# A fused attention and FP4 feed-forward kernel: a new instruction order on all engines, the last hidden tile in two steps, and half of the first norm on ScalarE

## The chip, the cores and the metric

The kernel runs on one core of a Trainium2 chip. The metric is the device time of one execution in microseconds. Before the change it is 207.05 us (median of 3 runs, 206.84 to 207.06). The five engines have names in the code and in the profile: TensorE is PE (its weight loads are PEld), VectorE is DVE, ScalarE is ACT, GpSimd is POOL and SyncE is SP.

## The reference

One pre-norm transformer layer without a mask, 2048 rows of 128 columns, float32:

```python
def _layernorm(x, axis=-1, eps=1e-05):
    return (x - mean) / sqrt(var + eps)

q, k, v = x @ Wq.T + bq, x @ Wk.T + bk, x @ Wv.T + bv
qk = q @ k.T
theta = 0.5 + 0.2 * sigmoid(qk) + 0.15 * tanh(qk) + 0.1 * relu(qk)
attn = softmax(theta)
out = (attn @ v) @ Wo.T + bo

def fp4_quant_dequant(x):            # blocks of 16 along the last axis
    scale = max(max(abs(block)) / 6.0, 1e-12)
    return nearest_of_grid(abs(block / scale)) * sign(block) * scale   # grid 0 .5 1 1.5 2 3 4 6

x = x + attention(layernorm(x))
gate, y = fp4(h) @ fp4(w_gate).T, fp4(h) @ fp4(w_up).T    # h = layernorm(x); 352 outputs each
x = x + fp4(silu(gate) * y) @ fp4(w_down).T
```

## The kernel before

The 2048 rows are 16 tiles of 128 rows. Everything stays on chip; x is read once and each result tile is written once.

**Head.** The first norm works on pairs of tiles. `statistics` (DVE, L729 to L734), a power of -0.5 on POOL (`inverse_deviations`, L297), then the normalized rows either on DVE (`normalize`, L747) or on ACT (`normalize`, L436, which needs the small product `shift` of L740). `NORM_ACT` says which pairs go to ACT. PE transposes the rows (L1271), makes keys and queries (L1287) and the values with the output weight folded in (`value_rows`, L1308). The FFN weights are quantized on DVE, ACT and POOL as well; `multiply_gate_up` (POOL, L315) ends that, and `gate_up_transposes` (PE, L1317) turns them.

**Attention of tile i.** `scores_half(i, h)` (PE, L1344) makes 1024 scores for 128 rows in two PSUM banks; two halves fill banks 0 to 3. ACT makes two tanh (L473, L476) and a relu in place (`rectify`, L479). DVE sums the two tanh (`tanh_sum`, L822) and adds the relu with a running maximum (`theta`, L835), which frees the PSUM half: the same half of tile i+1 waits for it. DVE subtracts the maximum (`below_maximum`, L842), PE transposes in four groups (`transposes`, L1351), ACT takes the exponential (L485), and PE multiplies by the values (`values`, L1363). DVE divides and adds the residual.

**FFN.** A quantization step n works on up to 480 columns: 128 of the normed rows of tile n and 352 of the hidden rows of tile n-2 (`STEPS`). Its stages are `row_maxima`, `row_scales`, `row_inverses` (DVE, L899, L907, L913), `scaled_rows` (POOL, L336), `magnitudes` (ACT, L508), `round_up` and `round_off` (DVE, L918, L924), `fp4_rows` (POOL, L344), `ffn_transposes` (PE, L1402) and `evacuate_ffn` (ACT, L518). Then PE makes `gate` (L1374), `up` (L1382) and `down` (L1392). ACT takes a tanh of the gate (`half_tanh`, L491), DVE finishes it (`gate_tanh`, L881; `times_up`, L890), and `result` (DVE, L943) adds the product of `down` to the residual, after which SP stores the tile. At the end the steps are split: step 15 is hidden 13, step 16 is rows 15, step 17 is hidden 14, step 18 is hidden 15. In the steps of `LATE` DVE does what POOL does elsewhere (L930, L938).

**Order.** There is no scheduler. Each engine runs a list of calls written out by hand, and semaphores make it wait for the others; what stands later in a list cannot pass what waits. `claim` makes PE wait until the last reader of a PSUM bank is through. `idle_products` (L1411) multiplies the identity by itself and is used by nobody. With `ffn_transposes(n)` the number n is a step; with `gate`, `up`, `down`, `result` it is a tile.

## Time and profile before

| | |
|---|---|
| median of 3 runs | 207.05 us (206.84 to 207.06) |
| the profiled execution | 207.02 us |
| its span | 205.0 us, so 2.0 us lie around it |
| PE | 196.7 us busy (96%) |
| DVE | 188.8 us busy (92%) |
| ACT | 162.7 us busy (79%) |
| POOL | 68.6 us busy (33%) |
| chain that ended last | PE 76%, DVE 14%, issue 3%, ACT 3%, DMA 2%, POOL 1% |

Instructions of one engine overlap a little, so the time that one takes from its engine is the distance to the next start when the engine is never idle, and not its own duration. The chain that ended last is followed back from the last instruction to what released each step. The granted clock of PE is given as a share of 2.4 GHz.

### The profile page before, as it was taken

What the parts mean: (1) busy time and instruction counts of PE and PEld (TensorE: products, weight loads), DVE (VectorE), ACT (ScalarE), POOL (GpSimd) and SP (SyncE); (2) the same over time, 40 slices, a digit from 0 to 9 for tenths busy, and PEclk for the clock granted to TensorE, in tenths of its full rate; (3) what the DMA queues carried; (4) which work ended last, traced back from release to release, by engine and by line L of the source; (5) the groups of instructions that cost most, each with busy time, mean ns of one, the idle gap of its engine ahead of it and who ended that gap; (6) DMA issues with size and microseconds to landing.
All of it is one profiled execution on the core that took longest, in us unless ns stands there. A gap on an engine that the chain in (4) does not pass through costs nothing.

```text
span 205.0 us, 4039 instructions
## 1 busy us (share of the span) xinstructions
PE 196.7 (96%) x1370; PEld 159.1 (78%) x1370; DVE 188.8 (92%) x436; ACT 162.7 (79%) x244; POOL 68.6 (33%) x89
## 2 busy tenths in 40 slices
PE   7899989999999999999999999999999999999794
PEld 7845668687888887787878888878787879897683
DVE  0999999999999999999999999999999999989781
...
DMA packets 4921, 3.21 MB, mean 16 GB/s; under 512 B 870, under 2 KB 4390, under 8 KB 4902
## 3 DMA queue, kind: packets, MB, share of 16 engines
...
q8 instruction: 11, 0.18, 0.4%
q14 instruction: 8, 0.07, 0.1%
HBM read 1.92 MB, written 1.05 MB: 14 GB/s over the span
## 4 chain that ended last, share of the span: by engine, by line
PE 76%; DVE 14%; issue 3%; ACT 3%; DMA 2%; POOL 1%; DVEq 0%; ACTq 0%; POOLq 0%
PE ps L1363 25%; PE ps L1344 19%; PE ps L1351 13%; PE ps L1392 5%; PE ps L1374 4%; PE ps L1382 3%; PE ps L1402 3%; DMA x_sb<-in_L_attn_x_dram 2%; PE ps L1287 2%; DVE xn L747 1%; DVE ub L835 1%; DVE stats L729 1%; DVE qsc L899 1%; PE ps L1308 1%; ACT ps L479 1%
## 5 line engine op out<-in xcount | busy, mean ns | idle before, releaser
L1363 PE MATMUL ps<-vo,probT 128*128 128x129 f32 x512 | 67.7, 275 | 0.0
L1363 PEld LDWEIGHTS ps<-vo,probT 128*128 128x128 f32 x512 | 63.5, 192 | 4.0 <-issue 0.7
L485 ACT ACTIVATE probT<-ps 128x512 f32<-128x512 f32 x64 | 38.1, 609 | 7.8 <-PE ps L1351 7.3
L822 DVE SCALAR_TENSOR_TENSOR th<-th 128x1024 f32<-128x1024 f32 x32 | 39.0, 1217 | 0.1
L1351 PE MATMUL ps<-ident,ub 128*128 128x128 f32 x256 | 36.8, 273 | 0.3 <-ACT probT L485 0.3
L473 ACT ACTIVATE th<-ps 128x1024 f32<-128x1024 f32 x32 | 33.1, 1036 | 2.1 <-PE ps L1344 2.0
L336 POOL TENSOR_TENSOR qv<-qsrc,qsc 128x480 f32<-128x480 f32 (+2 forms) x17 | 16.4, 965 | 54.9 <-DVE qsc L913 54.9
L1351 PEld LDWEIGHTS ps<-ident,ub 128*128 128x128 f32 x256 | 30.0, 141 | 4.9 <-issue 0.5
L479 ACT ACTIVATE ps<-ps 128x1024 f32<-128x1024 f32 x32 | 33.6, 1050 | 0.0
L476 ACT ACTIVATE th<-ps 128x1024 f32<-128x1024 f32 x32 | 33.3, 1042 | 0.0
L331 POOL TENSOR_TENSOR rs<-ve,minus_half 128x1 f32<-128x1 f32 x16 | 14.0, 877 | 31.1 <-DVE ve L869 31.1
L344 POOL TENSOR_TENSOR qdst<-qv,qsc 128x480 f32<-128x480 f32 (+2 forms) x17 | 16.4, 967 | 22.7 <-DVE qv L924 22.7
L835 DVE CUSTOM_DVE_ANT_0 ub<-ps,th,rmax 128x1024 f32<-128x1024 f32 x16 | 20.4, 1278 | 0.2
L835 DVE CUSTOM_DVE_ANT_0 ub<-ps,th 128x1024 f32<-128x1024 f32 x16 | 19.4, 1213 | 0.4 <-ACT ps L479 0.2
L1344 PE MATMUL ps<-kT_hi,qT_hi 128*128 128x512 f16 x64 | 19.1, 379 | 0.7 <-DVE rmax L835 0.7
L842 DVE TENSOR_SCALAR ub<-ub,rmax 128x2048 f32<-128x2048 f32 x15 | 19.2, 1280 | 0.1
L1344 PE MATMUL ps<-kT_hi,qT_lo 128*128 128x512 f16 x64 | 19.0, 379 | 0.0
L1344 PE MATMUL ps<-kT_lo,qT_hi 128*128 128x512 f16 x64 | 19.0, 379 | 0.0
L1411 PE MATMUL ps<-ident 128*128 128x128 f32 x104 | 15.4, 309 | 1.5 <-POOL ident L287 1.5
L1411 PEld LDWEIGHTS ps<-ident 128*128 128x128 f32 x104 | 14.8, 224 | 1.9 <-POOL ident L287 1.5
L518 ACT COPY ffT<-ps 128x512 f32<-128x512 f32 (+2 forms) x19 | 10.1, 534 | 7.5 <-PE ps L1402 7.5
L508 ACT ACTIVATE qm<-qv 128x480 f32<-128x480 f32 (+2 forms) x19 | 10.3, 541 | 6.4 <-POOL qv L336 3.4
...
## 6 DMA issues: line engine op xcount, KB each, us to landing
...
```

The lines of the kernel that those rows point to most:

```text
L336: nc.gpsimd.tensor_tensor(blocks(qv[:, n % 2, c]), blocks(qsrc[:, n % 2, c]), over(scales_of(n)[:, 2, :]), ALU.mult).then_inc(s_v, 1)
L473: nc.scalar.activation(th1[:, i % 2, half(h)], scores[h], ACT.Tanh, scale=0.5)
L476: nc.scalar.activation(th2[:, i % 2, half(h)], scores[h], ACT.Tanh).then_inc(s_tanh[h], 1)
L479: nc.scalar.activation(scores[h], scores[h], ACT.Relu).then_inc(s_relu[h], 1)
L485: nc.scalar.activation(probT[:, i % 2, bank_cols(g)], ps[:, b, :], ACT.Exp, scale=0.1).then_inc(s_exp[g], 1)
L822: nc.vector.scalar_tensor_tensor(out=t, in0=th2[:, i % 2, half(h)], scalar=1.5, in1=t, op0=ALU.mult, op1=ALU.add).then_inc(s_sum[h], 1)
L835: nc.vector.tensor_tensor_reduce(out=ub[:, i % 2, half(h)], in0=scores[h], in1=th1[:, i % 2, half(h)], scale=1.0, scalar=start, op0=ALU.ad ...
L842: nc.vector.tensor_scalar(t, t, rmax[:, i % 2, 1:2], None, ALU.subtract).then_inc(s_below, 1)
L1344: ins = nc.tensor.matmul(scores[h][:, c], q[:, cols], k[:, kc], start=first, stop=last)
L1351: ins = nc.tensor.transpose(ps[:, b, (t % 4) * P:(t % 4 + 1) * P], ub[:, i % 2, t * P:(t + 1) * P], ident[:, :])
L1363: ins = nc.tensor.matmul(ps_pv, probT[:, i % 2, t * P:(t + 1) * P], vo[:, t, 0:VC], start=t == 0, stop=t == NT - 1)
L1411: nc.tensor.matmul(ps[:, b, 0:P], ident[:, :], ident[:, :], start=True, stop=True)
```

## The change

Three parts. (1) `NORM_ACT` holds pairs 1, 3, 5 and 7 instead of 5 and 7. (2) The hidden rows of tile 15 are two steps, 18 with columns 0 to 255 and 19 with columns 256 to 351; `times_up(15)`, all stages of quantization, and `down(15)` exist once for each part, and DVE does both multiplications of both. (3) The lists of all four engines are in another order, `down` runs closer behind its step, and the idle products are 19 + 4 + 3 + 2 + 3 + 7 + 3 = 41 instead of 19 + 7 + 2 + 9 + 2 + 9 + 2 + 2 = 52.

```diff
-    LATE = (NT, NT + 2)
-    STEPS += [(None, NT - 3), (NT - 1, None), (None, NT - 2), (None, NT - 1)]
-    NORM_ACT = (5, 7)
+    LATE = (NT, NT + 2, NT + 3)
+    STEPS += [(None, NT - 3), (NT - 1, None), (None, NT - 2), (None, NT - 1), (None, NT - 1)]
+    PARTS = {len(STEPS) - 2: (0, 2), len(STEPS) - 1: (2, 3)}
+    NORM_ACT = (1, 3, 5, 7)
...
+        def chunks(n):
+            return PARTS.get(n, (0, 3)) if has_hidden(n) else (0, 0)
+        def steps_of_hidden(i):
+            return [n for n, (r, h) in enumerate(STEPS) if h == i]
...
         def quant_cols(n):
-            return slice(0 if has_rows(n) else D, QC if has_hidden(n) else D)
+            first, last = chunks(n)
+            return slice(0 if has_rows(n) else D + first * P, min(D + last * P, QC))
...
-            def times_up(i):
+            def times_up(i, part=0):
...
+                c = slice(chunks(n)[0] * P, min(chunks(n)[1] * P, INNER))
+                nc.vector.scalar_tensor_tensor(out=qsrc[:, n % 2, D + c.start:D + c.stop], in0=ga[:, c], scalar=0.5,
+                                               in1=ps_up[:, c], op0=ALU.mult, op1=ALU.mult).then_inc(s_h, 1)
...
-            def down(i):
+            def down(i, part=0):
...
-                for t in range(3):
+                for t in range(*chunks(n)):
...
-                ins.then_inc(s_dn, 1)
+                if chunks(n)[1] == 3:
+                    ins.then_inc(s_dn, 1)
```

PE, the place of `scores_half(1, 1)`, before. L1308 is `value_rows(3)`, L1411 the idle products, L1344 the scores, L1351 and L1317 the transposes of probabilities and of the gate weight, L1363 `values(0, 0)`.

```order
L1308 MATMUL ps<-wvoT,xnT 128x128 x4
L1411 MATMUL ps<-ident 128x128 x7
L1344 MATMUL ps<-kT_hi,qT_hi 128x512 x2
L1344 MATMUL ps<-kT_lo,qT_hi 128x512 x2
L1344 MATMUL ps<-kT_hi,qT_lo 128x512 x2
L1351 MATMUL ps<-ident,ub 128x128 x4
L1317 MATMUL ps<-ident,wgu_q 128x88 x4
L1351 MATMUL ps<-ident,ub 128x128 x4
L1363 MATMUL ps<-vo,probT 128x129 x4
L1351 MATMUL ps<-ident,ub 128x128 x4
```

The same place now, where the same lines are L1430, L1334, L1325, L1361, L1368 and L1380.

```order
L1430 MATMUL ps<-ident 128x128 x4
L1334 MATMUL ps<-ident,wgu_q 128x88 x4
L1325 MATMUL ps<-wvoT,xnT 128x128 x4
L1361 MATMUL ps<-kT_hi,qT_hi 128x512 x2
L1361 MATMUL ps<-kT_lo,qT_hi 128x512 x2
L1361 MATMUL ps<-kT_hi,qT_lo 128x512 x2
L1368 MATMUL ps<-ident,ub 128x128 x12
L1380 MATMUL ps<-vo,probT 128x129 x4
```

The weight transposes moved ahead of `value_rows(3)` and of the scores, and three groups of probability transposes stand in a row.

PE behind `values(15, 3)`, before: L1392 is `down`, L1402 `ffn_transposes`, L1374 and L1382 `gate` and `up`. The rows go from `down(9)` to `ffn_transposes(15)`.

```order
L1392 MATMUL ps<-wdT,ffT 128x128 x3
L1402 MATMUL ps<-ident,qdst 128x128 x4
L1392 MATMUL ps<-wdT,ffT 128x128 x3
L1374 MATMUL ps<-wguT,ffT 128x352
L1382 MATMUL ps<-wguT,ffT 128x352
L1411 MATMUL ps<-ident 128x128 x2
L1402 MATMUL ps<-ident,qdst 128x128 x4
L1392 MATMUL ps<-wdT,ffT 128x128 x3
L1374 MATMUL ps<-wguT,ffT 128x352
L1382 MATMUL ps<-wguT,ffT 128x352
L1411 MATMUL ps<-ident 128x128 x9
L1402 MATMUL ps<-ident,qdst 128x128 x3
```

Now (L1421 `ffn_transposes`, L1410 `down`, L1391 and L1399 `gate` and `up`), from `ffn_transposes(13)` to `ffn_transposes(15)` and `(16)`, which make one row.

```order
L1421 MATMUL ps<-ident,qdst 128x128 x4
L1410 MATMUL ps<-wdT,ffT 128x128 x3
L1391 MATMUL ps<-wguT,ffT 128x352
L1410 MATMUL ps<-wdT,ffT 128x128 x3
L1399 MATMUL ps<-wguT,ffT 128x352
L1430 MATMUL ps<-ident 128x128 x3
L1421 MATMUL ps<-ident,qdst 128x128 x4
L1430 MATMUL ps<-ident 128x128 x2
L1391 MATMUL ps<-wguT,ffT 128x352
L1399 MATMUL ps<-wguT,ffT 128x352
L1410 MATMUL ps<-wdT,ffT 128x128 x3
L1430 MATMUL ps<-ident 128x128 x3
L1421 MATMUL ps<-ident,qdst 128x128 x4
```

`down(9)` went ahead of `values(15, 0)`, and `down(12)` went ahead of `ffn_transposes(15)`.

DVE from `gate_tanh(15)` to the end, before (lines as in the section on the kernel).

```order
L881 SCALAR_TENSOR_TENSOR ga<-tg,ps 128x352
L890 SCALAR_TENSOR_TENSOR qsrc<-ga,ps 128x352
L899 TENSOR_REDUCE qsc<-qsrc 128x22
L907 TENSOR_SCALAR qsc<-qsc 128x22
L913 RECIPROCAL qsc<-qsc 128x22
L930 TENSOR_TENSOR qv<-qsrc,qsc 128x352
L943 TENSOR_TENSOR xbo<-ps,xbo 128x128
L918 SCALAR_TENSOR_TENSOR qv<-qm,qv 128x352
L924 SCALAR_TENSOR_TENSOR qv<-qm,qv 128x352
L938 TENSOR_TENSOR qdst<-qv,qsc 128x352
L943 TENSOR_TENSOR xbo<-ps,xbo 128x128 x2
```

Now, the first 12 of 21 instructions from the same call on (L892 `gate_tanh`, L930 and L936 `round_up` and `round_off` of step 17, L902 `times_up`, L911, L919, L925 the scales, L942 `scaled_rows`).

```order
L892 SCALAR_TENSOR_TENSOR ga<-tg,ps 128x352
L930 SCALAR_TENSOR_TENSOR qv<-qm,qv 128x352
L902 SCALAR_TENSOR_TENSOR qsrc<-ga,ps 128x256
L936 SCALAR_TENSOR_TENSOR qv<-qm,qv 128x352
L911 TENSOR_REDUCE qsc<-qsrc 128x16
L902 SCALAR_TENSOR_TENSOR qsrc<-ga,ps 128x96
L919 TENSOR_SCALAR qsc<-qsc 128x16
L911 TENSOR_REDUCE qsc<-qsrc 128x6
L925 RECIPROCAL qsc<-qsc 128x16
L919 TENSOR_SCALAR qsc<-qsc 128x6
L942 TENSOR_TENSOR qv<-qsrc,qsc 128x256
L925 RECIPROCAL qsc<-qsc 128x6
```

The rounding of step 17 now stands behind `gate_tanh(15)`, and the stages of the two parts alternate. Behind these rows come `result(13)`, `scaled_rows(19)`, then `round_up`, `round_off` and `fp4_rows` of step 18, `round_up` and `round_off` of step 19, `result(14)`, `fp4_rows(19)` and `result(15)`.

## Rows read from the trace of the kernel before

**Rows 1.** Page, part 1: busy us (share of the span) and instructions.
```profile
PE 196.7 (96%) x1370; PEld 159.1 (78%) x1370; DVE 188.8 (92%) x436; ACT 162.7 (79%) x244; POOL 68.6 (33%) x89
```

**Rows 2.** Stretches: length, busy time by engine, granted clock, DMA share, GB/s.
```profile
4.72:28.44 23.72, 21.67 (x124) 14.96 (x124) 22.76 (x78) 17.39 (x28) 12.90 (x16) 1.00 0.18 56
28.44:182.41 153.97, 153.56 (x1110) 125.55 (x1110) 150.28 (x315) 137.65 (x201) 49.22 (x58) 1.00 0.02 5
182.41:205.00 22.59, 18.23 (x124) 15.35 (x124) 15.74 (x45) 6.23 (x14) 5.54 (x7) 0.99 0.08 24
```

**Rows 3.** Timeline of PE, head: start, us, instruction, count, idle before.
```profile
25.15 1.05 PE L1308 MATMUL ps<-wvoT,xnT 128*128 128x128 f32 x8
...
28.44 0.60 PE L1344 MATMUL ps<-kT_hi,qT_hi 128*128 128x512 f16 x2 [0.67 <-DVE rmax L835]
...
30.32 0.47 PE L1317 MATMUL ps<-ident,wgu_q 88*128 88x88 f32 x4
```

**Rows 4.** Timeline of DVE, head.
```profile
9.17 0.60 DVE L747 TENSOR_SCALAR xn<-x_sb,mv,rstd 128x128 f32<-128x128 f32 x2
...
13.13 0.15 DVE L740 SCALAR_TENSOR_TENSOR nmr<-mv,rstd 128x2 f32<-128x2 f32 x1
...
27.10 1.27 DVE L835 CUSTOM_DVE_ANT_0 ub<-ps,th,rmax 128x1024 f32<-128x1024 f32 x1
...
30.76 0.28 DVE L782 RECIPROCAL wd_s<-wd_s 128x22 f32<-128x22 f32 x1
```

**Rows 5.** Timeline of ACT, head.
```profile
13.32 0.88 ACT L436 ACTIVATE xn<-x_sb,nmr,rstd 128x128 f32<-128x128 f32 x2 [0.15 <-DVE nmr L740]
...
25.73 1.02 ACT L479 ACTIVATE ps<-ps 128x1024 f32<-128x1024 f32 x1
```

**Rows 6.** Timeline of POOL, head.
```profile
25.35 2.08 POOL L315 TENSOR_TENSOR wgu_q<-wgu_q,wgu_s 88x512 f32<-88x512 f32 x1 [2.22 <-DVE wgu_q L789]
```

**Rows 7.** Timeline of PE, middle.
```profile
78.29 1.04 PE L1351 MATMUL ps<-ident,ub 128*128 128x128 f32 x8
79.58 0.66 PE L1351 MATMUL ps<-ident,ub 128*128 128x128 f32 x4 [0.25 <-ACT probT L485]
...
150.90 0.83 PE L1392 MATMUL ps<-wdT,ffT 128*128 128x128 f32 x6
151.57 0.60 PE L1351 MATMUL ps<-ident,ub 128*128 128x128 f32 x4
```

**Rows 8.** Timeline of PE, tail.
```profile
192.20 0.52 PE L1402 MATMUL ps<-ident,qdst 128*128 128x128 f32 x3 [0.84 <-POOL qdst L344]
...
193.29 0.33 PE L1402 MATMUL ps<-ident,qdst 128*128 128x128 f32 x1
194.06 0.83 PE L1374 MATMUL ps<-wguT,ffT 128*128 128x352 f32 x2 [0.45 <-ACT ffT L518]
...
201.69 0.91 PE L1392 MATMUL ps<-wdT,ffT 128*128 128x128 f32 x6 [0.21 <-ACT ffT L518]
```

**Rows 9.** Timeline of DVE, tail.
```profile
188.38 0.71 DVE L907 TENSOR_SCALAR qsc<-qsc 128x8 f32<-128x8 f32 x1
...
190.68 0.52 DVE L924 SCALAR_TENSOR_TENSOR qv<-qm,qv 128x352 f32<-128x352 f32 x1
191.11 0.51 DVE L890 SCALAR_TENSOR_TENSOR qsrc<-ga,ps 128x352 f32<-128x352 f32 x1
...
192.09 0.28 DVE L924 SCALAR_TENSOR_TENSOR qv<-qm,qv 128x128 f32<-128x128 f32 x1
192.29 0.17 DVE L907 TENSOR_SCALAR qsc<-qsc 128x22 f32<-128x22 f32 x1
...
195.43 0.52 DVE L881 SCALAR_TENSOR_TENSOR ga<-tg,ps 128x352 f32<-128x352 f32 x1
195.98 0.52 DVE L890 SCALAR_TENSOR_TENSOR qsrc<-ga,ps 128x352 f32<-128x352 f32 x1
...
202.63 0.29 DVE L943 TENSOR_TENSOR xbo<-ps,xbo 128x128 f32<-128x128 f32 x1 [2.07 <-PE ps L1392]
```

**Rows 10.** Timeline of POOL, tail.
```profile
188.28 0.79 POOL L336 TENSOR_TENSOR qv<-qsrc,qsc 128x352 f32<-128x352 f32 x1 [1.38 <-DVE qsc L913]
```

More of the change, by code:

```diff
@@ L1060, in _ @@
+            theta(5, 1)
+            normalize2(3)
+            below_maximum(5)
+            row_maxima(3)
+            tanh_sum(6, 0)
+            row_scales(3)
+            inverse_denominator(4)
+            row_inverses(3)
+            gate_tanh(2)
+            for j in range(6, 10):
                 theta(j, 0)
-                row_inverses(j - 3)
-                inverse_denominator(j - 2)
-                gate_tanh(j - 4)
+                times_up(j - 4)
                 residual(j - 2)
-                times_up(j - 4)
+                round_up(j - 3)
@@ L1066, in _ @@
                 statistics2(j - 2)
+                round_off(j - 3)
                 tanh_sum(j, 1)
                 aggregate2(j - 2)
[L1069 to L1080 removed]
+                result(j - 6)
+                variance_eps2(j - 2)
```

557 lines of the change are left out of this document (275 added, 282 removed).

## The prediction

> **What bounds the kernel now.** I read the page first: PE is busy for 96% of the span and DVE for 92% [rows 1], so no single engine leaves much, and an average does not say where it is left. The stretches say it [rows 2]. They are cut at two points of the timeline: 28.44, where PE starts `scores_half(1, 1)` behind its last wait of the head [rows 3], and 182.41, where the last `values` are through. Before 28.44 DVE is the fullest (22.76 of 23.72 us from the first statistics on), PE has waits and idle products. Between them PE is busy for 153.56 of 153.97 us. Behind 182.41 nobody is full: 22.6 us in which every engine waits for another, DVE at 15.7 and PE at 18.2 with idle products in it. The granted clock is 1.00, 1.00 and 0.99, so PE runs at 2.4 GHz throughout. From this follows how an order can pay: in the middle only by taking PE's own waits or its work away, in the head by starting `scores_half(1, 1)` earlier, in the tail by a shorter chain.
>
> The sum is made against the profiled execution, 207.02 us, of which 205.0 is its span. The median of the runs is 207.05, so a change of the span is taken over as it is. Three points carry it: the start of `scores_half(1, 1)`, the end of `values(15, 3)`, and from there `gate(15)` and the last addition on DVE.
>
> **Head: `scores_half(1, 1)`, now at 28.44.** It waits for `theta(0, 1)`, which starts at 27.10 and ends near 28.37 [rows 3, 4]. DVE loses two normalized pairs, 0.51 us each by the distance from 9.17 to the next start (0.60 less the overlap of 0.09), and gets two `shift` of 0.07 (0.15 less 0.08): -0.88. A reciprocal of 22 columns (0.28, some 0.22 of the queue) moves ahead: +0.22 [rows 4]. On DVE alone `theta(0, 1)` would be 0.66 us earlier, and PE could start near 27.8. Two things stand against it. ACT gets the two pairs, 0.88 us each (0.78 net) [rows 5], ahead of the very evacuations that DVE and PE wait for, and `rectify(0, 1)` ends at 26.75 already, only 0.35 before `theta(0, 1)` starts. Following the two lists in step, I find the last key projection 0.9 us later out of ACT than now, and the tanh and relu of tile 0 half of that later. And PE has got `gate_up_transposes(0)` and `value_rows(3)` ahead of `scores_half(1, 1)`. The transposes need `multiply_gate_up(0)`, which POOL starts at 25.35 and ends at 27.43 [rows 6] behind roundings on DVE that come at the same time as now. Then 27.43 + 0.1 for the semaphore + 0.30 for the transposes (0.47 less an overlap of 0.17 [rows 3]) + 0.90 for eight matmuls of `value_rows` at 0.112 (1.05 less the overlap of 0.15 [rows 3]) = 28.73. So the start moves by +0.3, and the 0.3 us of transposes are no longer behind it: 0. Bounds: if the POOL multiplication comes as much earlier as DVE alone would allow, -0.9; if ACT's 1.56 us all land in the path, +1.5. I take 0, because the POOL row is the nearest wait.
>
> **Middle.** PE is packed, so its work counts one for one. `down(9)` comes into it, 0.67 us from 150.90 to 151.57 [rows 7]: +0.67. At 78.29 eight transposes take 0.87 us at 0.109 each, and the next start only at 79.58, behind an exponential that must empty the bank: 0.42 lost [rows 7]. In the new loop `values` stand between such groups: -0.42. Against that, `transposes(0, 0)`, `(0, 1)` and `(0, 2)` now stand in a row, and the third needs the exponential of the first, for which the weight transposes filled in before: +0.2 (bounds 0 and 0.4 by the stall just named). `round_down` moves ahead of `tanh_sum(2, 0)`, about 1.0 us of DVE, and PE has `values(1, 0)` (0.9 us) moved ahead of the scores that wait for it, so I count nothing; without that cover it would be 1.0. I followed one turn of the new loop (tiles 6 to 9): PE needs 10.19 us, DVE 10.05, and the waits of PE for `theta`, for `gate_tanh` and for the exponentials each keep 0.4 us or more of room. The last `values` then end at 182.41 + 0.67 - 0.42 + 0.2 - 0.2 (two gaps of 0.1 near 39 us, where a projection waited for a bank that is now free earlier) = 182.66, a delay of 0.25, bounded by -0.7 and +1.0 without the head.
>
> **Tail up to `gate(15)`, now at 194.06 [rows 8].** It needs step 16, the rows of tile 15. Their `normalize2(15)` still comes behind `fp4_rows(14)` on POOL, in an order that has not changed, so it keeps its time (bounds 0 and +0.3 for the later `values`). From there to `fp4_rows(16)` DVE had among others `row_maxima(17)`, `row_scales(17)` and `row_inverses(17)` in the way. These now stand behind: 0.43 (the distance 190.68 to 191.11 for 352 columns [rows 9]) and two small ones of at most 0.2 each (192.09 to 192.29 for a small one) = -0.83. `round_off(15)` moves ahead of `gate_tanh(14)` and `round_up(16)`, 0.43 + 0.20 = 0.63, so `ffn_transposes(15)`, which waited 0.84 us for POOL [rows 8], starts that much earlier too, and `down(12)` (0.67), which stood between it and `ffn_transposes(16)`, stands ahead of both, where PE has only idle products. Both gates open together; with the delayed middle and one more tenth from the smaller lock stall below I take -0.95: `gate(15)` at 193.1. Bounds -1.4 and 0.
>
> **Tail behind `gate(15)`, the split.** Now 8.57 us from 194.06 to the addition at 202.63, of which 1.37 to `gate_tanh(15)` at 195.43 and 7.20 behind it. On DVE 352 columns cost 0.43 in a row of independent instructions and 0.55 when the next needs the last (195.43 to 195.98); 128 columns cost 0.20 [rows 9]. That is 1.03 ns per column and 0.07 fixed: 256 columns 0.33, 96 columns 0.17, and 0.12 more where one waits for the other. From `gate_tanh(15)` on, in us: `round_up(17)` 0.5, `times_up` of the first part 0.95, `round_off(17)` 1.25, maxima(18) 1.7, `times_up` of the second 2.0, `row_scales(18)` 2.25. Here `fp4_rows(17)` of POOL, released at 1.8, runs for 0.79, and this instruction waits for it. I read that from 188.38: a `row_scales` over 8 numbers takes 0.71 us and ends with the POOL instruction that began at 188.28 [rows 9, 10], where one over 22 numbers takes 0.17. So scales(18) ends near 2.65, inverses and scales of 19 run to 3.1, `scaled_rows(18)` 3.1, `scaled_rows(19)` 3.8 behind `result(13)`, ACT meanwhile, `round_up(18)` 4.1, `round_off(18)` 4.55, `fp4_rows(18)` 5.0, `round_up(19)` 5.35, `round_off(19)` 5.6, `result(14)` 5.75, `fp4_rows(19)` 5.95, one transpose 6.3, 0.77 to the product as from 193.29 to 194.06 for 128 columns [rows 8] 7.05, and the product's 0.94 to the addition (201.69 to 202.63) less four of six matmuls at 0.11, 0.5: 7.55. The split alone, with the rounding of step 17 put into it, so costs 0.35 more than before; it hides waits, but pays eight more instructions, and the last part is not started until the first is through. Bounds: -0.4 without the lock stall and with `round_up(17)` in time, +1.0 if `magnitudes(17)`, now behind `half_tanh(15)` on ACT, holds DVE.
>
> The page "SBUF — State Buffer" of the Trainium skill, section "SBUF: two separate sides", says that the port pair shared by VectorE and GpSimd is an exclusive lock for the whole instruction, also against a VectorE instruction with two operands in SBUF. By that rule `row_scales(18)` waits as worked out. The page "VectorE: DVE Perf Modes", section on the TRN2 errata, says that every small instruction pays a fixed latency and advises tiles of at least 512 elements; by it the split loses, which is the sign of my +0.35.
>
> **The sum.** -0.95 up to `gate(15)` (the middle's +0.25 is in it) and +0.35 - 0.1 for the first microsecond behind the gate, in which ACT is free at once: -0.7. 207.02 - 0.7 = 206.3.
>
> **The rivals.**
> The head pays too. DVE was the fullest engine there, and 0.88 us leave it. If DVE and not ACT or POOL sets the pace, the head gives -0.9 and the tail -0.7 with half of the lock stall gone: 207.0 - 1.7 = 205.3. For it speaks DVE's busy share in the head [rows 2]; against it that `rectify(0, 1)` is only 0.35 us ahead.
> The tail's gain is eaten. The middle is packed in both kernels, and some 1,100 matmuls in a new order with 1.5% of room on DVE need only two new waits such as the one at 79.58. Each costs 0.42: 206.3 + 0.7 = 207.0.
> ScalarE becomes the bound of the head, and the kernel is slower. Its two pairs of `normalize`, 1.56 us, stand ahead of the first weight evacuation and of `evacuate_rows(1)`, and each later stage on ACT is behind them. It decides once `rectify(0, 1)` comes more than 0.35 us + 0.3 us later than now; then `theta(0, 1)`, the scores and the packed 154 us behind move with it. At 1.5 us of delay: 207.02 + 1.5 - 0.7 = 207.8. For it speaks the sum of ACT's work; against it that ACT is idle for 6.3 of the 23.7 us of the head [rows 2].
>
> **How the numbers follow.** What a measurement can tell is about 0.2%, 0.4 us: faster is under 206.64, slower over 207.46. My forecast holds 0.44, the paying head 0.18, the eaten gain 0.18, the slower head (and other waits of its size) 0.20. A part of the forecast's own spread reaches over 206.64, about as much as the eaten gain gives below it: faster 0.62, same 0.19, slower 0.19. The range leaves out 0.1 at each side: 205.0 to 207.8; that of the forecast alone is 205.7 to 206.8.
>
> **What would show it.** In the new profile: PE's `scores_half(1, 1)` at 28.4 to 28.8 with a wait for POOL in front of the weight transposes (right), or near 27.8 (the head pays), or over 29.5 behind ACT (slower). The stretch from there to the last `values` at 153.9 to 154.3 us (right), over 154.8 (eaten). From the last `values` to `gate(15)` 10.4 us instead of 11.65. From `gate_tanh(15)` to the last addition 7.4 to 7.7 us, with a `row_scales` of 16 numbers that takes over 0.3 us beside POOL. I am wrong if the middle changes by more than 0.8 us either way, or if PE's granted clock falls in the tail, where eleven idle products less stand: none of the rows shows that clock below 0.99 in a stretch, so I give it nothing.

## The result: 207.7 us, slower, and where the 0.65 us come from

Over 8 runs each, the changed kernel takes 207.69 us (207.37 to 207.83) and the kernel before 207.04 us (206.84 to 207.20). The ratio is 1.0031, 95% interval 1.0021 to 1.0042. The forecast was 206.3 us and faster: wrong in sign, though inside its range. The profiled execution took 207.58 us with a span of 205.7 us, 0.7 more than before.

The page of the changed kernel, part 1, busy us (share of the span) and instructions, answers to [rows 1]:

```profile
PE 194.6 (95%) x1348; PEld 156.9 (76%) x1348; DVE 189.8 (92%) x442; ACT 164.4 (80%) x250; POOL 69.4 (34%) x89
```

PE has 2.1 us less to do, 22 matmuls, which are the eleven idle products that are gone, and the kernel is slower: the busy shares say nothing about it. The stretches, cut at the same two events as in [rows 2], do (changed kernel; the columns are those of that group):

```profile
4.72:29.56 24.84, 21.52 (x123) 14.52 (x123) 24.02 (x77) 20.27 (x33) 13.86 (x20) 1.00 0.18 52
29.56:183.54 153.98, 153.71 (x1114) 126.52 (x1111) 149.26 (x313) 136.04 (x200) 48.96 (x53) 1.00 0.02 5
183.54:205.70 22.16, 16.17 (x103) 12.68 (x102) 16.34 (x54) 6.60 (x16) 5.67 (x7) 0.96 0.07 21
```

| stretch | before | after | measured | forecast |
|---|---|---|---|---|
| start to `scores_half(1, 1)` | 28.44 | 29.56 | +1.12 | +0.29 (28.73) |
| from there to the last `values` | 153.97 | 153.98 | +0.01 | -0.04 (+0.25 less the 0.29) |
| from there to `gate(15)` | 11.65 | 10.97 | -0.68 | -1.2 |
| `gate(15)` to the last addition | 8.57 | 8.81 | +0.24 | +0.25 |
| last addition | 202.63 | 203.32 | +0.69 | -0.7 |

Of the 1.4 us between forecast and result, 0.83 arise in the head, 0.05 in the middle and 0.5 in the tail up to `gate(15)`. This says where the time stands; the experiments tell what it is worth.

**The head.** Timeline of PE, changed kernel, beside [rows 3]: start, us, instruction, count, idle before. L1334 is `gate_up_transposes(0)`, L1325 `value_rows(3)`, L1361 `scores_half(1, 1)`.

```profile
28.30 0.49 PE L1334 MATMUL ps<-ident,wgu_q 88*128 88x88 f32 x4 [0.97 <-POOL wgu_q L326]
28.63 1.09 PE L1325 MATMUL ps<-wvoT,xnT 128*128 128x128 f32 x8
29.56 0.59 PE L1361 MATMUL ps<-kT_hi,qT_hi 128*128 128x512 f16 x2
```

The wait is the predicted one, for POOL's `multiply_gate_up(0)` (L326). But it ends at 28.30 and not at 27.53. One step back, POOL in the changed kernel, beside [rows 6]: L313 `residual_row`, L318 `divide_gate_up`, L330 `divide_down`.

```profile
15.80 2.56 POOL L313 TENSOR_TENSOR xbo<-x_sb,bo_rows 128x128 f32<-128x128 f32 x6 [1.79 <-DVE bo_rows L778]
19.07 2.09 POOL L318 TENSOR_TENSOR wgu_q<-wgu_in,wgu_s 88x512 f32<-88x512 f32 x2 [0.72 <-DVE wgu_s L793]
...
21.53 0.78 POOL L330 TENSOR_TENSOR wd_q<-wd_in,wd_s 128x352 f32<-128x352 f32 x1
26.18 1.97 POOL L326 TENSOR_TENSOR wgu_q<-wgu_q,wgu_s 88x512 f32<-88x512 f32 x1 [3.86 <-DVE wgu_q L800]
```

The multiplication starts at 26.18 (25.35 before) behind DVE's rounding (L800), and DVE is late by its own small instructions. DVE, changed kernel, then the rows of the kernel before that answer to them:

```profile
17.54 0.46 DVE L786 TENSOR_SCALAR wgu_s<-wgu_s 88x64 f32<-88x64 f32 x1
17.92 0.49 DVE L788 TENSOR_SCALAR wgu_s<-wgu_s 88x64 f32<-88x64 f32 x1
...
19.41 0.76 DVE L786 TENSOR_SCALAR wd_s<-wd_s 128x22 f32<-128x22 f32 x1
20.08 0.16 DVE L788 TENSOR_SCALAR wd_s<-wd_s 128x22 f32<-128x22 f32 x1
...
20.48 1.31 DVE L765 SCALAR_TENSOR_TENSOR kT_lo<-ps,bias_col,kT_hi 128x512 f16<-128x512 f32 x2
21.71 1.68 DVE L833 SCALAR_TENSOR_TENSOR th<-th 128x1024 f32<-128x1024 f32 x1
...
24.70 0.68 DVE L797 SCALAR_TENSOR_TENSOR wgu_q<-wgu_m,wgu_q 88x512 f32<-88x512 f32 x1
```

```profile
17.89 0.18 DVE L775 TENSOR_SCALAR wgu_s<-wgu_s 88x64 f32<-88x64 f32 x1
...
19.65 1.40 DVE L754 SCALAR_TENSOR_TENSOR kT_lo<-ps,bias_col,kT_hi 128x512 f16<-128x512 f32 x2
20.97 1.44 DVE L822 SCALAR_TENSOR_TENSOR th<-th 128x1024 f32<-128x1024 f32 x1
...
23.71 0.17 DVE L775 TENSOR_SCALAR wd_s<-wd_s 128x22 f32<-128x22 f32 x1
...
23.87 0.68 DVE L786 SCALAR_TENSOR_TENSOR wgu_q<-wgu_m,wgu_q 88x512 f32<-88x512 f32 x1
```

A TENSOR_SCALAR (two stand behind each other for each scale) over 64 or 22 columns takes 0.17 to 0.18 us when POOL is idle, and 0.46 to 0.76 beside a POOL instruction, with whose end it ends: 19.41 + 0.76 = 20.17, and the first of the two divisions that start at 19.07 ends near 20.1. The one at 20.08 falls between the two divisions and takes 0.16. The new order puts six residual rows of POOL (15.80 to 18.36) beside the gate and up scales, and `divide_gate_up` beside the down scale. It also puts the down scale ahead of the remainder of the key; before, its two TENSOR_SCALAR stood behind `theta(0, 0)`. The remainder of the key starts at 20.48 instead of 19.65, `tanh_sum(0, 0)` (L833) takes 0.24 longer, and the rounding starts 0.83 later. This is the wait that the prediction worked out for `row_scales(18)` in the tail. The page "SBUF — State Buffer" of the Trainium skill, section "SBUF: two separate sides", names an exclusive lock on the port pair that VectorE and GpSimd share, held for the whole instruction. These rows of the head agree with it; below it is called the lock.

**The tail.** DVE, changed kernel, beside [rows 9]: L892 `gate_tanh(15)`, L930 and L936 `round_up` and `round_off`, L902 `times_up`, L911 maxima, L919 scales, L955 `result`.

```profile
195.87 0.52 DVE L892 SCALAR_TENSOR_TENSOR ga<-tg,ps 128x352 f32<-128x352 f32 x1 [1.36 <-ACT tg L498]
196.31 0.52 DVE L930 SCALAR_TENSOR_TENSOR qv<-qm,qv 128x352 f32<-128x352 f32 x1
196.75 0.41 DVE L902 SCALAR_TENSOR_TENSOR qsrc<-ga,ps 128x256 f32<-128x256 f32 x1
197.08 0.52 DVE L936 SCALAR_TENSOR_TENSOR qv<-qm,qv 128x352 f32<-128x352 f32 x1
197.51 0.41 DVE L911 TENSOR_REDUCE qsc<-qsrc 128x16 f32<-128x256 f32 x1
...
198.00 0.49 DVE L919 TENSOR_SCALAR qsc<-qsc 128x16 f32<-128x16 f32 x1
...
203.32 0.29 DVE L955 TENSOR_TENSOR xbo<-ps,xbo 128x128 f32<-128x128 f32 x1 [1.40 <-PE ps L1410]
```

DVE idles for 1.36 us and then has both the rounding of step 17 and the chain of the last tile to do. PE shows what the prediction had left out (changed kernel, beside [rows 8]; L1421 `ffn_transposes`, L1391 `gate`):

```profile
192.65 0.52 PE L1421 MATMUL ps<-ident,qdst 128*128 128x128 f32 x3 [0.35 <-POOL qdst L355]
193.73 0.33 PE L1421 MATMUL ps<-ident,qdst 128*128 128x128 f32 x1 [0.57 <-ACT ffT L525]
194.51 0.83 PE L1391 MATMUL ps<-wguT,ffT 128*128 128x352 f32 x2 [0.45 <-ACT ffT L525]
...
202.11 0.33 PE L1421 MATMUL ps<-ident,qdst 128*128 128x128 f32 x1 [0.46 <-ACT ffT L525]
```

`ffn_transposes(16)` and `(19)` go to the PSUM bank of the step before and wait until ACT has read that.

### The profile page after: what moved, and what is told of

It is laid out like the page before. It is cut to its first block, busy times and chain, and to the rows that moved or that the text cites. A ratio compares the mean times of both kernels' runs of the same rounds, so it can differ in the third digit from the quotient of the medians.

```text
span 205.7 us, 4013 instructions
## 1 busy us (share of the span) xinstructions
PE 194.6 (95%) x1348; PEld 156.9 (76%) x1348; DVE 189.8 (92%) x442; ACT 164.4 (80%) x250; POOL 69.4 (34%) x89
## 4 chain that ended last, share of the span: by engine, by line
PE 80%; DVE 13%; POOL 2%; DMA 2%; issue 2%; ACT 1%; DVEq 0%; ACTq 0%; POOLq 0%
PE ps L1380 28%; PE ps L1361 18%; PE ps L1368 14%; PE ps L1410 5%; PE ps L1391 5%; PE ps L1399 4%; PE ps L1421 3%; DMA x_sb<-in_L_attn_x_dram 2%; DVE stats L740 1%; DVE xn L758 1%; POOL wgu_q L326 1%; PE ps L1304 1%; ACT ffT L525 1%; DVE th L833 1%; DVE mv L743 1%
## 5 line engine op out<-in xcount | busy, mean ns | idle before, releaser
L1380 PE MATMUL ps<-vo,probT 128*128 128x129 f32 x512 | 67.4, 275 | 0.0
L1380 PEld LDWEIGHTS ps<-vo,probT 128*128 128x128 f32 x512 | 63.5, 192 | 4.1 <-DVE xbo L867 0.7
L833 DVE SCALAR_TENSOR_TENSOR th<-th 128x1024 f32<-128x1024 f32 x32 | 39.4, 1233 | 1.3 <-ACT th L483 1.3
L355 POOL TENSOR_TENSOR qdst<-qv,qsc 128x480 f32<-128x480 f32 (+2 forms) x17 | 23.7, 1396 | 41.7 <-DVE qv L936 41.7
L1368 PE MATMUL ps<-ident,ub 128*128 128x128 f32 x256 | 36.8, 273 | 0.3 <-ACT probT L492 0.3
L347 POOL TENSOR_TENSOR qv<-qsrc,qsc 128x480 f32<-128x480 f32 (+2 forms) x17 | 15.5, 911 | 58.5 <-DVE qsc L925 58.5
L1368 PEld LDWEIGHTS ps<-ident,ub 128*128 128x128 f32 x256 | 30.2, 141 | 6.0 <-issue 1.9
L1361 PE MATMUL ps<-kT_hi,qT_hi 128*128 128x512 f16 x64 | 19.0, 379 | 1.3 <-DVE kT_lo L765 1.3
L525 ACT COPY ffT<-ps 128x512 f32<-128x512 f32 (+3 forms) x20 | 10.1, 505 | 11.7 <-PE ps L1421 11.7
L1361 PE MATMUL ps<-kT_hi,qT_lo 128*128 128x512 f16 x64 | 19.0, 379 | 0.0
L1361 PE MATMUL ps<-kT_lo,qT_hi 128*128 128x512 f16 x64 | 19.0, 379 | 0.0
L515 ACT ACTIVATE qm<-qv 128x480 f32<-128x480 f32 (+4 forms) x20 | 10.4, 522 | 5.9 <-DVE qv L942 3.1
L1410 PE MATMUL ps<-wdT,ffT 128*128 128x128 f32 (+1 forms) x96 | 13.7, 278 | 0.4 <-ACT ffT L525 0.4
L1430 PE MATMUL ps<-ident 128*128 128x128 f32 x82 | 12.5, 313 | 1.5 <-POOL ident L298 1.5
L1430 PEld LDWEIGHTS ps<-ident 128*128 128x128 f32 x82 | 12.1, 228 | 2.1 <-POOL ident L298 1.5
```

The costliest lines, as they stand in the source:

```text
L355: nc.gpsimd.tensor_tensor(blocks(qdst[:, n % 2, c]), blocks(qv[:, n % 2, c]), over(scales_of(n)[:, 1, :]), ALU.mult).then_inc(s_xhq, 1)
L833: nc.vector.scalar_tensor_tensor(out=t, in0=th2[:, i % 2, half(h)], scalar=1.5, in1=t, op0=ALU.mult, op1=ALU.add).then_inc(s_sum[h], 1)
L1361: ins = nc.tensor.matmul(scores[h][:, c], q[:, cols], k[:, kc], start=first, stop=last)
L1368: ins = nc.tensor.transpose(ps[:, b, (t % 4) * P:(t % 4 + 1) * P], ub[:, i % 2, t * P:(t + 1) * P], ident[:, :])
L1380: ins = nc.tensor.matmul(ps_pv, probT[:, i % 2, t * P:(t + 1) * P], vo[:, t, 0:VC], start=t == 0, stop=t == NT - 1)
L1410: ins = nc.tensor.matmul(ps_dn, ffT[0:m, n % 2, D + t * P:D + (t + 1) * P], wdT[0:m, t, :], start=t == 0, stop=t == 2)
```

## The experiments

They ran in four groups, each on one chip with the kernel before beside it: the first four; `down(9)`, own bank, one step and `gate(12)`; the split alone, norm and split, old head; and the last two. Ratios are to the kernel before, with 95% intervals; times of one instruction are from the profiled run. "After" is the changed kernel at 207.69 us and 1.0031. Kernels of different groups are compared by these ratios; differences under 0.2 us (0.0010) between two of them are not told apart.

### The head

**The residual rows later.** The changed kernel with one edit in POOL's list:

```diff
+            divide_gate_up(0)
+            divide_gate_up(1)
+            divide_down()
             residual_row(0)
...
-            divide_gate_up(0)
-            divide_gate_up(1)
             residual_row(6)
-            divide_down()
             multiply_gate_up(0)
```

> The changed kernel, but POOL's list of the head has residual_row 0 to 6 behind divide_down instead of ahead of divide_gate_up. Theory A (a lock): in the changed kernel DVE's small row and weight scales of the head (L786 twice 0.46, 0.49, then 0.76 us, instead of 0.17) wait for POOL's six residual rows and two divisions; without the rows beside them the first two fall to 0.18, theta(0,0) starts 0.5 to 0.9 us earlier than at 23.55, and scores_half(1,1) starts near 28.8 instead of 29.56. Time about 0.7 us under the changed kernel, 207.0. Theory B (ScalarE is the bound of the head, because of two more normalized pairs): the last key evacuation on ACT ends near 20.7 in any case, so theta(0,0) moves by at most 0.3 us and the time by at most 0.3, 207.4.

Measured: 208.12 us (208.02 to 208.41), 1.0060 (1.0047 to 1.0073): slower still. POOL in this kernel:

```profile
18.28 2.09 POOL L318 TENSOR_TENSOR wgu_q<-wgu_in,wgu_s 88x512 f32<-88x512 f32 x2 [4.34 <-DVE wgu_s L839]
...
21.07 5.96 POOL L313 TENSOR_TENSOR xbo<-x_sb,bo_rows 128x128 f32<-128x128 f32 x7
26.98 1.06 POOL L326 TENSOR_TENSOR wgu_q<-wgu_q,wgu_s 88x512 f32<-88x512 f32 x1
```

The diagnosis holds and the cure does not. The two gate and up scales are back at 0.19 and 0.18 us (the down scale, beside a division as before, still takes 0.76) and `theta(0, 0)` starts at 22.76 instead of 23.55. But the seven residual rows, now beside the large instructions of DVE, take 0.85 us each instead of 0.43 (the last of them, from 24.99 on, 2.03 beside the second rounding of the weight and a `tanh_sum`), end at 27.0, and hold `multiply_gate_up(0)` themselves; `scores_half(1, 1)` starts at 29.44. What was saved on DVE was paid on POOL, in the same lock. That explains why nothing is won, but not why 0.5 us are lost. The next collision does (DVE L879 is `tanh_sum`, here `(1, 1)`):

```profile
33.84 2.11 DVE L879 SCALAR_TENSOR_TENSOR th<-th 128x1024 f32<-128x1024 f32 x1
33.81 1.06 POOL L326 TENSOR_TENSOR wgu_q<-wgu_q,wgu_s 88x512 f32<-88x512 f32 x1 [5.35 <-DVE wgu_q L846]
```

`multiply_gate_up(1)` starts 0.03 us ahead of `tanh_sum(1, 1)`, which takes 2.11 us. In the changed kernel DVE starts first (34.18, POOL at 34.34): there DVE takes 1.21 and POOL 1.97. The 0.9 us stand on DVE now, and PE waits 0.33 us for the `theta` behind it, at 37.43.

**The weight transposes behind the scores.** `gate_up_transposes(0)` on PE again behind `transposes(0, 0)`:

```diff
-            gate_up_transposes(0, 7)
             value_rows(3, 5)
...
             transposes(0, 0, 4)
+            gate_up_transposes(0, 7)
```

> The changed kernel, but on PE gate_up_transposes(0) stands behind transposes(0,0) as it did before, instead of ahead of value_rows(3) and scores_half(1,1). Theory A (PE's wait for multiply_gate_up(0) on POOL is paid in full): scores_half(1,1) starts right behind theta(0,1), at about 29.15 instead of 29.56, and the wait of 0.42 us ahead of the third group of transposes goes, since the weights fill it; the scores of tile 2 start 0.4 us earlier and the time falls by 0.4, 207.3. Theory B (DVE is the bound of the first tiles anyway): PE only waits later, for theta of tile 1 or 2, and the time stays at 207.7.

Measured: 207.61 us (207.43 to 207.73), 1.0031 (1.0020 to 1.0042), as after. `scores_half(1, 1)` starts at 29.03, 0.53 earlier, behind `theta(0, 1)`; 0.16 of it is left at the last addition (203.16 against 203.32 us). `theta(0, 1)` itself starts only 0.13 earlier (27.69 against 27.82), in code that the edit does not touch: PE came forward and DVE did not.

**Both.**

> The changed kernel with both: residual rows 0 to 6 behind divide_down on POOL, and gate_up_transposes(0) behind transposes(0,0) on PE. If the head's delay of 1.1 us is made of these two, scores_half(1,1) starts at 28.3 to 28.5 and the time is 1.1 us under the changed kernel, 206.6. If ScalarE's two pairs are the cause, at most 0.4 us come back: 207.3.

Measured: 207.10 us (206.96 to 207.53), 1.0010 (1.0001 to 1.0019). The two together bring 0.6 us by the medians, 0.4 by the ratios (0.0021 of 207), of the 0.65 that separate the kernels. The two edits do not add up: the later rows bring 0.5 us beside the restored PE order (207.10 against 207.61), and beside the changed one they cost 0.4 to 0.6 (208.12, against after by the medians and by the ratios). The one profile is of its slowest run, with `scores_half(1, 1)` at 29.16 and `multiply_gate_up(0)` at 1.98 us, so it does not show how the median run gets there. ScalarE stands close behind the lock: in the first of the three kernels the remainder of the second key waits 0.37 us for its evacuation by ACT, and in this one 0.46.

**The norm alone.** The kernel before with `NORM_ACT = (1, 3, 5, 7)`, the two pairs at the head of ACT's list and two `shift` on DVE:

```diff
-    NORM_ACT = (5, 7)
+    NORM_ACT = (1, 3, 5, 7)
...
-            normalize(0, 1)
+            shift(0, 1)
```

> The kernel before, with one part of the change alone: NORM_ACT holds pairs 1, 3, 5 and 7; DVE has shift where it had normalize for pairs 0,1 and 1,1, and ACT normalizes them first of all and behind evacuate_rows(0). Theory A (DVE bounds the head): theta(0,1) starts 0.4 to 0.7 us earlier than at 27.10 and the time falls by as much, 206.5. Theory B (ACT has the path): the key evacuations come 0.5 us later, scores_half(1,1) starts at 28.9 or later and the time is 207.5. Between them, no change within 0.2 us, if the two cancel.

Measured: 206.74 us (206.51 to 207.10), 0.9991 (0.9982 to 0.9999). `scores_half(1, 1)` starts at 28.00, 0.44 earlier, and the last addition comes 0.22 earlier (202.41 against 202.63). So the alternation is not what slows the head: whatever ACT's 1.56 us cost is less than what DVE gains. Half of the gain is given back near 133 us, where PE stands for 0.3 us in front of an `ffn_transposes`, for 0.1 before.

**The old head with the new rest.** The lists of the kernel before (with the alternating norm) up to `transposes(0, 1)`, behind that the new order, with the two edits of the tail that are shown below (own bank, `gate(12)` ahead):

> The changed kernel with another head: all four lists are those of the kernel before with the alternating norm up to about transposes(0,1), and from there on the new order, with the weight rounding of w_down where it was before; steps 16 and 19 use PSUM bank 1, and gate(12) stands ahead of transposes(15,0). Theory A (the changed kernel loses all of its time in the head): scores_half(1,1) starts near 28.0 instead of 29.56, and with the two small repairs of the tail the time is 206.0 to 206.3. Theory B (a packed middle that needs a certain pace of DVE gives an early start back): the start is at 28.0, but the last values end only 0.7 us or less earlier than at 183.5, and the time is 206.8 or more.

Measured: 207.50 us (207.25 to 207.70), 1.0025 (1.0016 to 1.0034). PE starts `scores_half(1, 1)` at 27.94, 1.6 us before the changed kernel, and has nothing of it left at tile 5: `scores_half(5, 0)` starts at 58.97, in the changed kernel at 58.91, in the kernel before at 58.34. PE, DVE and POOL in this kernel (DVE L899 is `below_maximum`, here `(1)`):

```profile
27.94 0.61 PE L1461 MATMUL ps<-kT_hi,qT_hi 128*128 128x512 f16 x2 [0.70 <-DVE rmax L892]
...
37.98 0.63 PE L1468 MATMUL ps<-ident,ub 128*128 128x128 f32 x4 [0.86 <-DVE ub L899]
...
35.63 2.21 DVE L899 TENSOR_SCALAR ub<-ub,rmax 128x2048 f32<-128x2048 f32 x1
...
35.06 4.49 POOL L313 TENSOR_TENSOR xbo<-x_sb,bo_rows 128x128 f32<-128x128 f32 x6
```

PE waits 0.86 us for `below_maximum(1)`, and this takes 2.21 us where the changed kernel needs 1.29 (at 36.85): where the two lists are joined, six residual rows of POOL stand in a row beside it, and they take 0.75 us each. `tanh_sum(2, 0)` behind it takes 1.47 instead of 1.22. DVE is 1.22 us ahead of the changed kernel at `below_maximum(0)` (27.92 against 29.14) and 0.37 behind it at the `theta` of 48.60 (48.23). The rows name 1.7 us of losses between the two: 0.93 and 0.25 in the lock, 0.31 of waiting for PE, and 0.22 for a reciprocal of 22 columns that stands here. So this kernel has a collision of its own, and it does not tell what the early start is worth with the new rest. The kernel with the weights behind does tell that a start which PE alone gains does not carry to the end.

### The middle

**`down(9)` back.** In the changed kernel it stands ahead of `values(14, 0)`, one tile earlier than the section on the change says.

```diff
-            down(9)
             values(14, 0)
...
             values(15, 3)
+            down(9)
```

> The changed kernel, but down(9) stands behind values(15,3) again instead of behind transposes(14,1). Theory A (the middle is packed, so 0.67 us of down(9) in it are paid in full, while in the tail they lay in PE's waiting time): the last values end 0.67 us earlier, near 182.8, gate(15) and the end come 0.4 to 0.6 us earlier, 207.2. Theory B (the tail's chain begins with ffn_transposes(13), which must then wait for down(9)): ffn_transposes(13) stays at 183.5 and the time at 207.7, so that moving it brought and cost nothing.

Measured: 207.65 us (207.61 to 207.72), 1.0039 (1.0026 to 1.0052), as after. PE where `down(9)` stood in the changed kernel (at 171.36, between these two rows):

```profile
170.74 0.60 PE L1468 MATMUL ps<-ident,ub 128*128 128x128 f32 x4
171.59 0.82 PE L1480 MATMUL ps<-vo,probT 128*128 128x129 f32 x5 [0.24 <-DVE xbo L913]
```

Without it PE stands for 0.4 us here until DVE's addition has emptied the bank of the product. Counted from `scores_half(15, 0)` the last `values` start only 0.16 us earlier instead of 0.67, `gate(13)` starts 0.25 us later, and `gate(15)` at the same time (194.52 and 194.51). In the new order `down(9)` hides a wait in the middle and costs nothing at the end.

**`gate` behind the scores.** One turn of the loop takes 10.31 us in the changed kernel (89.07 to 99.39) and 10.20 before (87.10 to 97.30). Most of the difference sits in `gate` (0.67 us to the next start when it follows `values` directly, 0.59 behind scores), so it was moved behind `scores_half(j, 1)` for tiles 2 to 6:

```diff
-            gate(4)
-            values(6, 3)
             scores_half(8, 1)
+            gate(4)
+            values(6, 3)
             up(4)
```

> The changed kernel, but on PE gate(2) to gate(6) stand behind scores_half(j,1), as before, instead of behind values(j-2,2). In the changed kernel one turn of the loop takes 10.31 us against 10.20, and the second pass of each gate comes 371 ns behind the first instead of 296. Theory A (gate directly behind the long row of values pays 0.075 us each time): the turn falls to 10.23, the scores of tile 11 start 0.37 us earlier than at 120.01, and the time falls by 0.3, 207.4. Theory B (DVE paces the loop at 10.3 us): no change.

Measured: 209.89 us (209.80 to 210.06), 1.0142 (1.0129 to 1.0155); both theories missed. PE in one turn of this kernel (L1491 `gate`, L1499 `up`, L1468 transposes):

```profile
97.13 0.76 PE L1491 MATMUL ps<-wguT,ffT 128*128 128x352 f32 x2
...
98.61 0.76 PE L1499 MATMUL ps<-wguT,ffT 128*128 128x352 f32 x2
99.65 0.66 PE L1468 MATMUL ps<-ident,ub 128*128 128x128 f32 x4 [0.28 <-DVE ga L938]
```

`gate` is at 0.59 again, and PE waits 0.45 us per turn (98.61 + 0.59 = 99.20 to 99.65) because `gate_tanh` reads the bank that the next transposes want. The turn is 10.71 us, and 0.4 us in five turns are 2.0 of the 2.2 us. A saving of 0.08 was bought with a wait of 0.45: in the loop `gate` stands where it must.

### The tail

**Own PSUM bank for steps 16 and 19.**

```diff
-            ffn_transposes(16, 0)
+            ffn_transposes(16, 1)
...
-            ffn_transposes(19, 0)
+            ffn_transposes(19, 1)
```

(with `evacuate_ffn` to match)

> The changed kernel, but ffn_transposes and evacuate_ffn of steps 16 and 19 use PSUM bank 1, which is free then, instead of bank 0 that steps 15 and 18 use right ahead of them. Theory A (the two waits of PE for ScalarE's copy, 0.57 us before step 16 and 0.46 before step 19, are what the prediction left out): ffn_transposes(16) starts 0.2 us earlier, right behind fp4_rows(16), gate(15) too, step 19 starts 0.1 earlier, and the time falls by 0.3, 207.4. Theory B (the data of both steps come as late as the bank): no change over 0.1.

Measured: 207.37 us (207.20 to 207.56), 1.0025 (1.0016 to 1.0035). `gate(15)` starts 0.12 and the last addition 0.20 us earlier, and the median is 0.28 under that of `down(9)` back in the same group; by the ratios (0.0006 under after, 0.1 us) it is not told from the changed kernel. So 0.2 for the bank claim is what the profiles show. The wait in front of step 16 only changes its reason, to 0.46 us for DVE's `fp4_rows(16)`.

**The last tile in one step.** `PARTS` empty, `LATE` and `STEPS` as before, the rest of the new order kept:

```diff
-    PARTS = {len(STEPS) - 2: (0, 2), len(STEPS) - 1: (2, 3)}
+    PARTS = {}
```

> The changed kernel without the split: step 18 takes all 352 hidden columns of tile 15, DVE has one times_up(15), and the rest of the order stays. Theory A (the split costs more than it hides: eight more instructions on DVE, and the second part is started late): from gate_tanh(15) to the last addition 7.0 to 7.2 us plus 0.9 for the rounding of step 17 that stands in it and is now less covered, against 7.45, so that the time lies between -0.3 and +0.5 of the changed kernel. Theory B (the split pays): the stretch is 8.0 us or more and the time 208.2. The sign tells: under 7.45 the split loses, over it the split wins.

Measured: 208.22 us (208.09 to 208.86), 1.0074 (1.0061 to 1.0088), 0.5 slower than after. From `gate_tanh(15)` to the last addition the profiled run, 208.63 us, takes 8.79 us instead of 7.45. Part of that is another thing. The stretches of this kernel (length, PE, PEld, DVE, ACT, POOL busy, granted clock, DMA share, GB/s) and its last row of PE:

```profile
202.00:204.00 2.00, 1.34 (x7) 1.31 (x6) 0.00 (x0) 0.48 (x1) 0.00 (x0) 0.64 0.11 33
204.00:206.70 2.70, 0.35 (x2) 0.05 (x1) 0.29 (x1) 0.00 (x0) 0.00 (x0) 0.50 0.08 24
...
202.72 1.62 PE L1500 MATMUL ps<-wdT,ffT 128*128 128x128 f32 x6 [0.66 <-ACT ffT L535]
```

The granted clock falls to 0.50, the 1.2 GHz level, behind products between which PE waited for 0.62, 0.40 and 0.66 us, and the last product takes 1.62 us instead of 0.91 [rows 8]. At the full clock the stretch would be 8.1 (an estimate, 8.79 less 0.71), still 0.65 longer than with the split. The two longest of the five runs (208.63 and 208.86) have a mean granted clock of 0.99, the other three (208.09 to 208.22) one of 0.999 or 1.00: the median does not have this fall, and its 0.5 us are the split's.

**`gate(12)` ahead of `transposes(15, 0)`**, with `half_tanh(12)` ahead of `exponential(15, 1)` on ACT:

```diff
-            transposes(15, 0, 0)
             gate(12)
+            transposes(15, 0, 0)
```

> The changed kernel, but gate(12) stands ahead of transposes(15,0) on PE and half_tanh(12) ahead of exponential(15,1) on ACT, as before. Theory A (DVE waits 0.54 us for this tanh at 179.56 while a quarter of below_maximum and the rounding of step 13 stand behind it, and that delay runs through step 14 and normalize2(15) to gate(15)): gate_tanh(12) starts 0.5 us earlier, fp4_rows(14) and normalize2(15) 0.4 earlier, and the time falls by 0.4, 207.3. Theory B (the chain of the tail begins with the last values on PE): no change over 0.1.

Measured: 207.40 us (207.18 to 207.65), 1.0027 (1.0017 to 1.0036). `gate_tanh(12)` waits 0.21 us for ACT instead of 0.54. Counted from `scores_half(1, 1)`, which starts 0.15 later here, `gate(15)` and the last addition come 0.2 earlier; by the ratio (0.0004 under after, 0.1 us) the kernel is not told from the changed one.

**The split alone, on the kernel before.** Only the last tile's step is divided, everything ahead of `gate_tanh(15)` stays (DVE's list; ACT and PE get the calls of step 19, in a bank of its own):

```diff
             gate_tanh(15)
-            times_up(15)
+            times_up(15, 0)
             row_maxima(18)
+            times_up(15, 1)
             row_scales(18)
+            row_maxima(19)
...
-            idle_products(2, 3)
-            down(15)
+            ffn_transposes(19, 1)
+            down(15, 0)
+            down(15, 1)
```

> The kernel before, with the split alone: hidden rows of tile 15 in steps 18 and 19, the stages of both parts in the order of the changed kernel, but the rounding of step 17 stays ahead of gate_tanh(15), and step 19 uses PSUM bank 1. From gate_tanh(15) to the last addition the kernel before needs 7.20 us. Theory A (the split pays once nothing stands in it, by the 0.65 us at full clock by which the changed kernel beat its own unsplit form): 6.5 us, time 206.3. Theory B (eight more instructions eat it, as the prediction had it): 7.2 us or more, time 207.0 or more.

Measured: **205.96 us (205.89 to 206.13), ratio 0.9954 (0.9941 to 0.9966)**, faster than both kernels. DVE in it:

```profile
194.16 0.53 DVE L974 SCALAR_TENSOR_TENSOR qv<-qm,qv 128x352 f32<-128x352 f32 x1 [0.63 <-ACT qm L525]
...
195.24 0.52 DVE L936 SCALAR_TENSOR_TENSOR ga<-tg,ps 128x352 f32<-128x352 f32 x1
195.80 0.42 DVE L946 SCALAR_TENSOR_TENSOR qsrc<-ga,ps 128x256 f32<-128x256 f32 x1
...
196.75 0.17 DVE L963 TENSOR_SCALAR qsc<-qsc 128x16 f32<-128x16 f32 x1
...
201.77 0.29 DVE L999 TENSOR_TENSOR xbo<-ps,xbo 128x128 f32<-128x128 f32 x1 [1.38 <-PE ps L1508]
```

The rounding of step 17 is through before `gate_tanh(15)`, the `row_scales` of 16 numbers takes 0.17 us with POOL idle instead of 0.49 beside it, and from `gate_tanh(15)` to the last addition it is 6.53 us, against 7.20 before and 7.45 after. That is 0.67 of the 1.0 us by the medians; 0.2 of the profiled run is an earlier start of `scores_half(1, 1)` (28.24), in code that the edit does not touch, and the rest is not located. While the second part is on DVE, the first is on ACT and PE. By the page "VectorE: DVE Perf Modes" of the Trainium skill, section on the TRN2 errata, each instruction pays a fixed latency and tiles should have 512 elements or more. The latency is in these rows (0.42 us for 256 columns, 0.24 to 0.26 for 96), but the conclusion does not hold here: the chain is bound by what waits for what, and two parts of 256 and 96 end 0.67 us sooner than one of 352.

**The split and the norm on the kernel before.**

> The kernel before, with the first norm alternating (as in the run of that part alone, which was 0.1 us under the kernel before in time and 0.44 in the start of scores_half(1,1)) and the split of the run above. If the parts add, their sum: 206.0 to 206.2. If the head's gain is lost in the middle, the same as the split alone.

Measured: 206.26 us (206.01 to 206.31), 0.9964 (0.9950 to 0.9977). The norm adds nothing to the split; the time is 0.3 over the split alone, at the edge of what can be told.

**Step 17 early.** The changed kernel with the scales of step 17 again between those of step 16, its rounding ahead of `gate_tanh(15)`, `magnitudes(17)` ahead of `half_tanh(15)` on ACT, and own banks:

```diff
             times_up(14)
+            row_maxima(17)
             round_up(16)
+            row_scales(17)
             round_off(16)
+            row_inverses(17)
             fp4_rows(16)
...
-            gate_tanh(15)
             round_up(17)
-            times_up(15, 0)
             round_off(17)
+            gate_tanh(15)
+            times_up(15, 0)
```

> The changed kernel, but DVE makes the scales of step 17 in between those of step 16 and its rounding ahead of gate_tanh(15), as the kernel before does, ACT takes magnitudes(17) right behind the copy of step 16, and steps 16 and 19 use PSUM bank 1. The changed kernel has 7.44 us from gate_tanh(15) to the last addition, the kernel before with the split alone 6.53. Theory A (the rounding of step 17 behind gate_tanh(15) eats 0.9 us of the split's gain, and what it gives to gate(15) is less): gate(15) 0.3 to 0.6 us later than at 194.4, the stretch 6.5 us, time 207.2 or less, against 207.37 with the banks alone. Theory B (the two are one trade: 0.84 us of step 17 stand in one place or the other): gate(15) 0.8 later, time 207.4.

Measured: 207.67 us (207.43 to 209.26), 1.0055 (1.0031 to 1.0079): no gain. `gate_tanh(15)` to the last addition is 6.71 us, against 7.37 with the own banks alone (7.45 after), but `gate(15)` comes 11.40 us behind the last `values`, against 10.83 (10.97 after): -0.66 and +0.57. The two orders of step 17 trade one for the other. The profiled run also started 0.36 later in the head, in code that the edit does not touch; `scores_half(1, 1)` starts between 29.29 and 29.92 in the seven profiles with that same head. Three of its seven runs are above 208.3 us, which widens the interval; their mean granted clock is 0.99, that of the other four 0.997 or more. Why these three have it and the others not is open.

## Why the prediction was wrong, step by step

- **Head, 28.73 for the start of `scores_half(1, 1)`: 0.83 too early.** The step that failed is "behind roundings on DVE that come at the same time as now". The wait named was the right one, and so were the 0.30 and 0.90 behind it (28.30 to 29.56 is 1.26, for 1.20). The roundings come 0.83 later. The prediction had seen the port lock at work in the tail, and did not look for it where POOL's residual rows had moved beside DVE's scales in the head. The rival in which ScalarE becomes the bound gave the right size of the time (207.8) by the wrong engine: the norm alone moves the scores 0.44 earlier. That size was luck; ScalarE stands close behind all the same, since with less of the lock the remainder of the second key waits 0.37 to 0.46 us for it.
- **Middle: 153.98 against a forecast of 153.9 (182.66 less 28.73).** The size is right. The sum of its terms is not tested one by one: `down(9)`, +0.67 in the sum, measured +0.16 and nothing at the end; the three groups of transposes in a row, +0.2 with bounds 0 and 0.4, cost 0.42 (30.85 + 0.87 = 31.72 to 32.14); the wait at 79.58 is gone as forecast; the turn is 10.31 and not 10.19. Taking the start of the middle as the point that carries everything was the deeper fault: with the weights behind it moved 0.53 and the end 0.16. With the old head PE gained 1.6 us and lost them by tile 5, 0.9 of them in a second collision of residual rows with DVE.
- **Tail up to `gate(15)`: -0.68 for -1.2.** The step "it keeps its time (bounds 0 and +0.3)" for step 16 failed: `fp4_rows(14)` starts 3.45 us behind the last `values` instead of 2.98. The wait of `gate_tanh(12)` for ACT, 0.54 us, is part of it: with 0.33 less of that wait `fp4_rows(14)` comes 0.2 earlier, counted from `scores_half(1, 1)`. The rest is not shown. And `ffn_transposes(16)` waits for a bank, which the prediction did not see, 0.12 us at `gate(15)`.
- **Tail behind `gate(15)`: +0.24 for +0.25, of two wrong parts, so by luck.** The `row_scales` of 16 numbers beside POOL took 0.49 us as foreseen (0.3 or more was the mark), and `gate_tanh(15)` to the end 7.45 for 7.55. But "the split alone, with the rounding of step 17 put into it, so costs 0.35" mixes two things: the split brings 0.67 (6.53 against 7.20), and the rounding behind `gate_tanh(15)` with the lock costs most of the other 0.92 (7.45 against 6.53; 0.08 of it is the bank of step 19, 7.37 with its own). The split wins where the prediction had it lose.
- **The clock, "I give it nothing": held.** The changed kernel has eleven idle products fewer, three in the head and eight in the tail. Its granted clock (same columns as the stretches above):

```profile
202.00:204.00 2.00, 1.17 (x7) 0.89 (x7) 0.29 (x1) 0.32 (x2) 0.00 (x0) 1.00 0.11 33
204.00:205.70 1.70, 0.00 (x0) 0.00 (x0) 0.00 (x0) 0.00 (x0) 0.00 (x0) 0.51 0.13 39
```

It falls only behind the last addition, when no engine works. The last product takes 1.01 instead of 0.91 us at the full clock, since its last two matmuls wait for the copy of the second part. In the unsplit kernel the fall came before the last product and cost 0.7 us in the profiled run.

The rival "the tail's gain is eaten" has the right sum of a small move in the middle, but its two new waits of PE are not there over the whole stretch: PE's wait in the middle is 0.27 us, less than the 0.41 before.

What stays open: why `gate` takes 0.08 us more directly behind `values`; why the head's start varies by 0.6 us from profile to profile; what the old head would be worth with the new rest if the six residual rows did not fall beside `below_maximum(1)`; and where 0.3 of the 1.0 us of the split alone come from. How the two edits of the head together reach 207.10 us is not seen in a profile of a median run.
